# Both layer norms ahead of the attention from one set of statistics, and the doubly normalised rows written first

**Trace summary.** One profiled execution on the slowest core, in us unless ns is written; L12 is line 12 of the kernel. 1 busy time (PEld: TensorE's weight loads), 2 busy tenths in 40 slices (PEclk: granted clock), 3 DMA queues, 4 the chain that ended last, 5 costly groups with the idle time before them and its releaser, 6 DMA issues. The chain is left out here.

```text
span 572.6 us, 9976 instructions
## 1 busy us (share of the span) xinstructions
PE 456.5 (80%) x3534; PEld 281.6 (49%) x3534; DVE 289.9 (51%) x1065; ACT 179.6 (31%) x396; POOL 164.9 (29%) x222
## 2 busy tenths in 40 slices
PE   1994999997832276786878888887958899999996
PEld 1753566663520022443444454454547555676764
DVE  7431343442791275767866777822553532434434
ACT  1220233321200022443434455564520322333320
POOL 4064123232150162145115511100541073223230
PEclk9999899998985555999879999998998699999999
DMA  9994900003105515404300420000000014000014
GB/s 238 167 359 130 263 26 24 19 24 113 50 11 68 70 20 72 61 3 57 55 6 7 69 42 3 4 2 2 1 0 1 0 52 125 15 24 19 24 40 131
DMA packets 42188, 34.34 MB, mean 60 GB/s; under 512 B 4604, under 2 KB 36700, under 8 KB 42140
## 3 DMA queue, kind: packets, MB, share of 16 engines
q1 hardware_dynamic: 39420, 28.21, 23.9%
q0 software_dynamic: 2432, 5.00, 2.7%
q10 hardware_dynamic: 288, 0.50, 0.3%
HBM read 16.16 MB, written 11.05 MB: 48 GB/s over the span
## 5 line engine op out<-in xcount | busy, mean ns | idle before, releaser
L1050 DVE CUSTOM_DVE_ANT_0 att_shared_sg<-att_scores,masks 128x256 bf16<-128x256 f32 (+1 forms) x256 | 91.0, 413 | 40.3 <-PE att_scores L1159 22.2
L958 ACT ACTIVATE att_shared_aT<-att_turned 128x512 f32<-128x512 f32 (+1 forms) x128 | 67.8, 581 | 91.3 <-PE att_turned L1192 91.3
L471 DVE TENSOR_TENSOR m_a<-m_bank,m_sg 128x512 f32<-128x512 f32 x44 | 30.4, 692 | 89.3 <-ACT m_sg L364 89.3
L159 POOL DMA_INDIRECT m_results<-expert_results,row_of_slot x44 | 42.2, 959 | 100.4 <-ACT expert_results L354 94.9
L580 PE MATMUL m_bank<-Wg,m_xsT 128*128 x88 | 47.2, 619 | 0.0
L598 PE MATMUL m_bank<-Wd,m_eT 128*128 x352 | 46.6, 275 | 0.0
L581 PE MATMUL m_bank<-Wu,m_xsT 128*128 x88 | 45.9, 604 | 0.0
L598 PEld LDWEIGHTS m_bank<-Wd,m_eT 128*128 128x128 f32 x352 | 42.8, 192 | 0.3
L1209 PE MATMUL att_out<-att_shared_aT,att_v_ones 128*16 128x128 f32 x992 | 41.2, 284 | 1.0 <-ACT att_shared_aT L958 0.6
L315 POOL DMA_INDIRECT m_sorted_rows<-h_rows,m_put_at x32 | 31.0, 969 | 38.0 <-DVE m_put_at L446 28.8
L1174 PE MATMUL att_turned<-masksT,identb 128*128 128x512 bf16 (+1 forms) x128 | 40.4, 400 | 0.8
(11 more groups left out here) (169 smaller groups left out, 754.5 us busy)
## 6 DMA issues: line engine op xcount, KB each, us to landing
att_k_stack<-att_split SPq DMA_DIRECT2D x48, 64.0 KB
att_q_stack<-att_split SPq DMA_DIRECT2D x48, 64.0 KB
m_sorted_rows<-m_xs SPq DMA_DIRECT2D x2, 1419.0 KB, 17.0
m_xs<-m_sorted_rows SPq DMA_DIRECT2D x4, 516.0 KB, 5.6
m_results<-zeros SPq DMA_DIRECT2D x2, 1024.0 KB, 8.9
z_rows<-m_results SPq DMA_DIRECT2D x8, 256.0 KB, 3.8
Wg<-L_ffn_Wg SPq DMA_DIRECT2D x1, 1792.0 KB, 21.3
Wu<-L_ffn_Wu SPq DMA_DIRECT2D x1, 1792.0 KB, 18.4
```

What stands on the lines that cost most here:

```text
L159: pool.indirect_dma_start(C.y_dram[tag], bass.IndirectOffsetOnAxis(C.row_of[:, i:i + 1], 0), C.ys[:, i % 4, :], None).then_inc(C.y_stored[ ...
L471: dve.tensor_tensor(a[:, i % 2, :], pU[i % 2][:, :], sg[:, i % 2, :], ALU.mult).then_inc(e_a, 1)
L958: act.activation(dst, src, ACT.Exp).then_inc(s_exp, 1)
L1050: dve.tensor_tensor_reduce(junk[:, n % 4, keys], pS[bank % 3][:, i, keys], C.masks32[:, keys], 1.0, -3e38, ALU.add, ALU.max, mx[:, t % 4, ...
```

**Old kernel.**

| | before |
|---|---|
| median of 3 runs (lowest to highest) | 571.12 us (569.31 to 574.21) |
| profiled execution, its own time | 574.42 us |
| its span in the trace | 572.6 us |
| busy in the span: PE, PEld, DVE | 456.5, 281.6, 289.9 us |
| busy in the span: ACT, POOL | 179.6, 164.9 us |
| mean granted TensorE clock | 0.911 of full speed |

**Task.**

```python
def _layernorm(x, axis=-1, eps=1e-05):
    m = jnp.mean(x, axis=axis, keepdims=True)
    v = jnp.var(x, axis=axis, keepdims=True)
    return (x - m) / jnp.sqrt(v + eps)

def _block(x, norm1_w, norm1_b, ...):          # the attention
    h = _layernorm(x, norm1_w, norm1_b)        # the second norm in a row
    Q, K, V = (proj(wq), proj(wk), proj(wv))   # from h
    ...                                        # rope, window of 125, softmax
    x = x + jnp.einsum('btd,ed->bte', attn_out, wo) * ls1
    h2 = _layernorm(x, norm2_w, norm2_b)
    f = jax.nn.gelu(h2 @ w1.T + b1) @ w2.T + b2
    return x + f * ls2

x = x + 0.5 * _L0_ffn_ref(_layernorm(x), ...)   # mixture of experts
x = x + _L0_attn_ref(_layernorm(x), ...)        # the first norm in a row
x = x + 0.5 * _L0_ffn_ref(_layernorm(x), ...)
```

**Patch.** Step 0 forms both variances from the first statistics: v + eps, and v(1 + eps) + eps * eps, whose power -0.5 is the product of both factors. One GpSimd power handles eight columns in place of two of four. Step 1 now writes h from x, and step 2 writes z from x; the statistics of z are gone. In chunk 0 the fifth product of the shared expert stands ahead of step 1, and step 2 follows step 1 at once, ahead of the sum.

```diff
--- before.py
+++ after.py
@@ -749,6 +749,9 @@
         stats = sb("stats", [P, NT, 6])
         mv = sb("mv", [P, NT, 2])
         rstd = sb("rstd", [P, NT])
+        both_var = sb("both_variances", [P, NCH, 2, CH])
+        both_rstd = sb("both_rstds", [P, NCH, 2, CH])
+        minus_half = sb("minus_half", [P, 2 * CH])
         h, hT = C.h, C.hT
         paired = sb("paired_weights", [D, 4, D])
         part = sb("rope", [P, 2, 2, 512])
@@ -884,10 +887,14 @@
             norms = [0]
 
             def norm(c, s):
-                if s in (2, 4):
+                if s in (1, 2, 4):
                     return
                 norms[0] += 1
                 pool.wait_ge(s_var, norms[0])
+                if s == 0:
+                    pool.tensor_tensor(both_rstd[:, c, :, :], both_var[:, c, :, :],
+                                       minus_half[:, :].rearrange("p (k t) -> p k t", k=2), ALU.pow).then_inc(s_rstd, 1)
+                    return
                 pool.tensor_tensor(rstd[:, CH * c:CH * c + CH], mv[:, CH * c:CH * c + CH, 1],
                                    C.c[:, Consts.HALF:Consts.HALF + CH], ALU.pow).then_inc(s_rstd, 1)
 
@@ -905,6 +912,7 @@
                 ch.link(pool.tensor_copy(p2, rest))
                 pool.tensor_tensor(p3, rest, p2, ALU.subtract).then_inc(s_ms, 1)
 
+            ch.link(pool.memset(minus_half[:, :], -0.5))
             for i in range(NS - LEFT, NS):
                 scatter_result(pool, C, "m1", i)
             pool.wait_ge(C.s_w2, 16 * C.N_W2)
@@ -988,15 +996,18 @@
                                                  ALU.mult, ALU.add).then_inc(s_comb, 1)
                     dve.wait_ge(s_comb, hi)
                 if s in (1, 2, 4):
-                    dve.wait_ge(s_rstd, norms[0])
+                    if s != 2:
+                        dve.wait_ge(s_rstd, norms[0])
                     for t in range(lo, hi):
-                        src, dst = (x_sb[:, t, :], z[:, t, :]) if s == 1 else (z[:, t, :], h[:, t, :])
-                        last = dve.tensor_scalar(dst, src, mv[:, t, 0:1], rstd[:, t:t + 1],
-                                                 ALU.subtract, ALU.mult)
-                    if s != 1:
+                        src = x_sb[:, t, :] if s < 3 else z[:, t, :]
+                        dst = z[:, t, :] if s == 2 else h[:, t, :]
+                        scale = both_rstd[:, c, 2 - s, t - lo:t - lo + 1] if s < 3 else rstd[:, t:t + 1]
+                        last = dve.tensor_scalar(dst, src, mv[:, t, 0:1], scale, ALU.subtract, ALU.mult)
+                    if s == 2:
+                        ch.link(last)
+                    else:
                         last.then_inc(s_h, 1)
-                        return
-                    ch.link(last)
+                    return
                 if s == 3:
                     dve.wait_ge(s_free, job[("out", c * CH + CH - 1, 2)] + 1)
                 src = x_sb if s == 0 else z
@@ -1006,7 +1017,12 @@
                 for t in range(lo, hi):
                     last = dve.bn_aggr(mv[:, t, :], stats[:, t, :])
                 ch.link(last)
-                dve.tensor_scalar(mv[:, lo:hi, 1], mv[:, lo:hi, 1], EPS, None, ALU.add).then_inc(s_var, 1)
+                if s == 0:
+                    dve.tensor_scalar(both_var[:, c, 0, :], mv[:, lo:hi, 1], EPS, None, ALU.add)
+                    dve.tensor_scalar(both_var[:, c, 1, :], mv[:, lo:hi, 1], 1.0 + EPS, EPS * EPS,
+                                      ALU.mult, ALU.add).then_inc(s_var, 1)
+                else:
+                    dve.tensor_scalar(mv[:, lo:hi, 1], mv[:, lo:hi, 1], EPS, None, ALU.add).then_inc(s_var, 1)
                 norms[0] += 1
 
             def proj(c, s):
@@ -1062,10 +1078,10 @@
             for k in range(4):
                 shared.dve_mult(dve, k)
             norm(0, 0)
+            shared.dve_mult(dve, 4)
             norm(0, 1)
-            shared.dve_mult(dve, 4)
+            norm(0, 2)
             shared.dve_add(dve, 0)
-            norm(0, 2)
             shared.dve_mult(dve, 5)
             shared.dve_mult(dve, 6)
             shared.dve_mult(dve, 7)
@@ -1083,7 +1099,7 @@
 
             nth_norm = {}
             for e in timeline:
-                if e[0] == "norm" and e[2] in (2, 4):
+                if e[0] == "norm" and e[2] in (1, 4):
                     nth_norm[e[1], e[2]] = len(nth_norm) + 1
 
             def start(e):
@@ -1096,7 +1112,7 @@
 
             def turn(c):
                 start(("turn", c))
-                pe.wait_ge(s_h, nth_norm[c, 2])
+                pe.wait_ge(s_h, nth_norm[c, 1])
                 for j in range(CH):
                     last = pe.transpose(pM[:, P * j:P * j + P], h[:, CH * c + j, :], ident)
                 last.then_inc(s_full, 1)
```

**Forecast.** The prediction took three things to bound the attention in turn, in the opening the wait for the stacks; 0.3 + 0.8 + 0.2 = 1.3 us saved took 571.1 to 569.8 us, range 565.0 to 573.5.

**Effect.** Change in run time: +1.1%.

The change made the kernel slower. Its median was 578.19 us (575.97 to 581.21) against 573.49 us for the kernel before (569.31 to 581.65), a ratio of 1.011 with a 95% interval of 1.0058 to 1.0162.

What follows compares the result with a forecast made beforehand.

Steps and rivals of the forecast that it cites:

- the sum: Whole kernel: 0.3 + 0.8 + 0.2 = 1.3 us saved, 0.2%, from 571.1 to 569.8 us.
- The opening gains 0.2 to 0.5 us: Chunk 0, before the first scores: the projections, and so VectorE's k split, come 0.2 to 0.5 us earlier.
- Chunk 1's earlier h is worth nothing: Opening: h comes some 3 us earlier, into TensorE's idle stretch before 195.62 us, so it gains nothing.
- Chunk 2's saved statistics give back about 0.8 us: Round at 234.06 us, between two scores' row maxima: up to 1.4 us of VectorE may return, probably about 0.8.
- Chunk 3 gives 0 to 0.5 us: Round ending at 288.7 us: TensorE waited until 288.62 anyway, presumably for the stack's DMAs; worth nothing to 0.5 us.
- The way to the slower side: GpSimd, ahead of the next stacks' splits: doubled power time delays three chunks about 1 us each, ending at 574.0 us.

**Why the prediction was wrong.**

The prediction was 569.8 us, 1.3 us less than before, from 0.3 us in the opening, 0.8 us at chunk 2 and 0.2 us at chunk 3. The kernel became 1.1% slower, some 6 us. Two causes were found, and neither was in the sum. The step that failed is the one from VectorE's saved time among the scores to the kernel's time: it asked when VectorE ends, not which transfer TensorE would wait for next, and it put TensorE's idle time and its clock at nothing.

**The main cause: TensorE came early to chunk 1's first scores, had to wait there, and the wait cost it its clock.** With the three new tiles declared last, so that all other tiles stand where they stood, the change alone took 576.42 us against 572.71 us, a ratio of 1.0076 (1.005 to 1.0102). In that run TensorE had done its work ahead of those scores 37.95 us after the first scores of chunk 0, where it took 40.21 us before. It then had to wait 2.94 us, and 1.15 us more for row maxima whose DMAs were issued behind the k stack's; before the change these waits were 0.74 and 0.25 us. The trace names nothing for the wait of 2.94 us; with the change in chunks 0 and 1 alone the same wait, 2.26 us there, is put down to the DMAs of the k stack. The granted clock then fell from 1.00 to 0.5 for about 7 us (10 us in the changed kernel itself). With idle matmuls put into both waits, which only keep TensorE busy, the clock stayed at 1.00 and the time was 573.7 us against 573.75 us, a ratio of 1.000 (0.9971 to 1.0028). With only seven matmuls, which left 1.53 and 1.13 us of idle time, the clock fell all the same. The Trainium skill (TensorE: Matmul & The Clock Gate, What's actually happening) says that the array runs at half clock by default and that activity releases it. These runs agree: 0.5 behind the two waits, 1.00 with both filled.

It is not chunk 2's saved statistics that made TensorE early. With the change in chunks 0 and 1 alone, and chunk 2 as before, the waits were 2.26 and 1.12 us, the clock fell, and the ratio was 1.0088; with the change in chunks 2 and 3 alone there was neither the wait nor the fall. What was shorter in every trace with chunks 0 and 1 changed is a wait for the DMAs of tile 1's row maxima near 222 us: 1.4 to 1.6 us, where it was 3.70 us before. That is all of the 2.3 us by which TensorE came early with the tiles last.

**The second cause: the new tiles moved the stacks.** They take 288 bytes a partition, and all tiles declared behind them moved from 192 to 224 past a multiple of 256 bytes. Declared and never used in the kernel before, they cost 0.33% (ratio 1.0033, 1.0001 to 1.0065), and the first stacks took 27.03 us from issue to scores in place of 26.53. With 64 bytes of padding instead, which put the stacks at a multiple of 256, it took 23.55 us, and the kernel ran at a ratio of 0.9857. The measured steps of that stretch, which holds other transfers too, are thus +1.9% and -11%. The Trainium skill (DMA: Bandwidth & Descriptors, How a descriptor splits into AXI transactions) says that a transaction starts at a multiple of 256 bytes and that bytes ahead of the wanted ones still cost beats. An estimate by that rule of the Trainium skill is 39 beats for a row of 1024 bytes from 224, 38 from 192 and 32 from 0, so +2.6% and -16%: the same directions as measured, and somewhat more.

Point by point:

- *The opening gains 0.2 to 0.5 us.* The mechanism was right: the k stack was issued 0.53 us earlier. But the moved tiles made the stacks land 0.57 us slower, and the first scores started at 195.66 us, where they had started at 195.62. With the tiles declared last they started at 194.62.
- *Chunk 1's earlier h is worth nothing*, since TensorE waits for the stacks. It came 4.3 us earlier (turned at 170.30 in place of 174.60) and indeed gained nothing in the opening. But the change in chunks 0 and 1 alone brought the wait and the fall of the clock at 236 us, which the sum put at nothing.
- *Chunk 2's saved statistics give back about 0.8 us.* This step failed. VectorE's round did end last ahead of chunk 1's first scores before the change (TensorE's wait of 0.74 us named it), but the k stack was the next to bind: those scores started 14.6 to 14.9 us after that stack's issue in every changed variant that waited for it, and 15.3 us after it in the kernel before. By these figures an estimate of what the round could give back is 0.4 to 0.7 us and no more. Nothing of it was seen: counted from the first scores of chunk 0, those of chunk 1 came after 40.96 us before, 41.13 us after, 40.88 us with the tiles declared last, and 42.21 us with the change in chunks 2 and 3 alone (41.90 us with nothing but the tiles).
- *Chunk 3 gives 0 to 0.5 us.* No run takes chunk 3 by itself, so this term stays open.
- *A clock that moves.* The profile of before showed half clock from 167 to 228.5 us and again from 273 and from 290 us; the prediction took no account of it. A wait that is free in time was priced at nothing, and it was not free.
- *The way to the slower side: the power of eight columns takes twice as long and delays the next stacks by 1 us in three chunks* (571.1 and three times 1 us is 574.1, not the 574.0 that was written). The size was near (1.75 us in place of 1.05), and chunk 1's k stack was issued 0.65 us later, counted from the first scores. But with the power for z taken later that delay was gone, and the time stayed at 578.75 us. It is not the cause.

What stays open: with the change in chunks 2 and 3 only, the kernel lost as much (ratio 1.0097, a third of it by the moved tiles, if they cost the same there) without a fall of the clock at 236 us; there the clock rose only near 234.9 us, some 6 us later than before, and no run shows why. So the wait and the fall, with the moved tiles, explain the loss of the whole change, and not that of this half. Nor do the parts add up: chunks 0 and 1 alone gave 1.0088, all chunks 1.011. No run shows why the row maxima of tile 1 land earlier once chunks 0 and 1 are changed. And no run put the idle matmuls into the kernel before, so it is not shown that they would gain nothing there; its waits at 236 us leave them 0.74 and 0.25 us.

**What to carry to other kernels.**

Before pricing work taken off an engine, find the wait that would end last once it is gone: here the k stack landed an estimated 0.4 to 0.7 us ahead of VectorE, so no more than that could come back. Price idle time of TensorE too: 2.94 and 1.15 us of it were followed by 7 us at half clock. Where a trace shows the granted clock fall and rise, read it by stretch in both traces, and test with idle matmuls in the suspected wait. In this kernel a new tile moved every tile declared behind it, so declare a new one last, and look at where tiles that DMAs read and write start within 256 bytes.

**What the runs showed of the hardware that was not expected.**

- Copies of 1024-byte rows between tiles of SBUF depended on where both tiles start within 256 bytes (they moved together): from the issue of the first of 24 copies to the use of the last (with two rotary tables loaded behind them) 23.55 us at 0, 26.53 at 192, 27.03 at 224. The 64 bytes of padding made the whole kernel 1.4% faster.
- GpSimd's power took 1.02 us for 128x4 and 1.65 us for 128x8 at the same place among the scores: by these an estimate of 0.16 us for each further column, where its subtraction of 128x16 took 0.22 us in all.
- A run with more matmuls was faster: eighteen matmuls that compute nothing brought the kernel with the tiles last from a ratio of 1.0076 to 1.000.
